# An attention and mixture-of-experts block: leftover combines on GpSimd, products and key norms moved, down products behind the value products

### What is the reference?

```python
x = L0_attn_x                                   # (4, 1024, 256)
xn = _layernorm(x, axis=-1)
s = _L0_attn_ref(xn, w_qkv, b_qkv, w_out, b_out)          # 16 heads of 16, causal softmax
g = _silu(_L0_ffn_ref(xn, w_gate_router, w_gate_proj, w_up_proj, w_down_proj))
x = x + s * g
# inside the expert part:
topk_scores, topk_idx = jax.lax.top_k(scores, 2)
topk_probs = jax.nn.softmax(topk_scores, axis=-1)
hidden = jax.nn.silu(gate) * up
out = jnp.einsum('bsef,edf,bse->bsd', hidden, w_down_proj, weights)
```

### What was edited?

The combines and most of the silus that are left over at the end of the chunks run on GpSimd for all batches but the last, ahead of the scatter of the next batch. The first half of the query-key product is made before the last normalisations, the second half after the first low part of the attention, and the two other norm groups come after the transpose of the largest key. Four value tiles are projected ahead of the last value product of the batch. The four transfers of the shift rows are two, each to two partitions. In a chunk the down product comes after the value product, and the copy of its result is at the start of the next chunk on VectorE.

```diff
 # SyncE: load_shift
-                    for side in range(SIDES):
-                        rows_of = slice((2 * quad + side) * 2 * NT, (2 * quad + side + 1) * 2 * NT)
-                        for n in range(2):
-                            at = side * HALF + SROWS + n
-                            sp.dma_start(q_stack[i][at:at + 1].bitcast(F32), shift[n][rows_of].bitcast(F32)).then_inc(stack_loaded[i], 16)
+                    rows_of = slice(SIDES * quad * 2 * NT, SIDES * (quad + 1) * 2 * NT)
+                    for n in range(2):
+                        at = slice(SROWS + n, 2 * HALF, HALF)
+                        sp.dma_start(q_stack[i][at].bitcast(F32), shift[n][rows_of].bitcast(F32)).then_inc(stack_loaded[i], 16)
 # GpSimd
+                def combine(b, t):
+                    pool.wait_ge(comb_done, NT * b + t)
+                    pool.wait_ge(gathered[t % SECONDS], 16 * TOPK * (NT // SECONDS * b + t // SECONDS + 1))
+                    nc.gpsimd.tensor_scalar(ffn[:, t, :], ffn[:, t, :], prob[:, b % 2, 0, t:t + 1], None, ALU.mult).then_inc(comb_step, 1)
+                    pool.wait_ge(comb_step, NT * b + t + 1)
+                    nc.gpsimd.tensor_scalar(second[:, t % SECONDS], second[:, t % SECONDS], prob[:, b % 2, 1, t:t + 1], None,
+                                            ALU.mult).then_inc(comb_scaled, 1)
+                    pool.wait_ge(comb_scaled, pooled_combines(b, t))
+                    nc.gpsimd.tensor_tensor(ffn[:, t, :], ffn[:, t, :], second[:, t % SECONDS], ALU.add).then_inc(comb_done, 1)
+
+                def silu(b, t):
+                    pool.wait_ge(ffn_done, NT * b + t)
+                    pool.wait_ge(comb_act, NT * b + t + 1)
+                    nc.gpsimd.tensor_scalar(act_out[:, t % 2], act_out[:, t % 2], 1.0, None, ALU.add).then_inc(act_raised, 1)
+                    pool.wait_ge(act_raised, pooled_silus(b, t))
+                    nc.gpsimd.tensor_tensor(ffn[:, t, :], ffn[:, t, :], act_out[:, t % 2], ALU.mult).then_inc(ffn_done, 1)
...
                     if b + 1 < B:
+                        for t in range(combines(b)[0], NT):
+                            combine(b, t)
+                        for t in range(combines(b)[1], NT - 2):
+                            silu(b, t)
                         scatter(b + 1)
 # TensorE
                         if t == 1:
-                            norms(b, K_NORM_FIRST)
+                            norms(b, K_NORM_FIRST[:1])
                         if t == 2:
                             across_keys(b)
+                            norms(b, K_NORM_FIRST[1:])
...
+                        if c >= PV_LAG:
+                            weigh_values(b, c - PV_LAG)
                         if 0 <= i - 3 < NTILES:
                             down(b, i - 3)
-                        if c >= PV_LAG:
-                            weigh_values(b, c - PV_LAG)
...
-                    for g in range(BCHUNKS - PV_LAG, BCHUNKS):
+                    for g in range(BCHUNKS - PV_LAG, BCHUNKS - 1):
                         weigh_values(b, g)
                     if b + 1 < B:
-                        for t in range(NT):
+                        for t in range(V_BANKS):
+                            project_values(b + 1, t)
+                    weigh_values(b, BCHUNKS - 1)
+                    if b + 1 < B:
+                        for t in range(V_BANKS, NT):
                             project_values(b + 1, t)
 # ScalarE
                             if b:
-                                for t in range(tanhs(b - 1), NT):
+                                for t in range(combines(b - 1)[0], NT):
                                     out_tanh(b - 1, t)
...
                     if b + 1 < B:
+                        for t in range(tanhs(b), combines(b)[0]):
+                            out_tanh(b, t)
+                        act.wait_ge(pv_done, BCHUNKS * (b + 1))
                         for t in range(NT):
                             read_values(b + 1, t)
 # VectorE
-                    product(b, 0)
-                    product(b, 1).then_inc(products_done, 1)
                     for t in range(NT + 1):
+                        if t == 1:
+                            largest_key(b)
                         if b and t < NT:
                             attn_low_part(b - 1, t)
-                        if t == 1:
-                            largest_key(b)
+                        if t == 0:
+                            if b == 0:
+                                product(0, 0)
+                            product(b, 1).then_inc(products_done, 1)
...
                         i = c - ffn_start(b)
+                        if 0 <= i - 4 < NTILES:
+                            rows_out(b, i - 4)
                         if 0 <= i < NTILES:
                             rows_low(b, i)
...
-                        if 0 <= i - 3 < NTILES:
-                            rows_out(b, i - 3)
...
-                    for t in range(combines, NT):
-                        combine(b, t)
-                    for t in range(silus, NT):
-                        silu(b, t)
+                    if b + 1 == B:
+                        for t in range(combines(b)[0], NT):
+                            combine(b, t)
+                        for t in range(combines(b)[1], NT):
+                            silu(b, t)
                     normalise(b, 2)
                     normalise(b, 3)
                     if b + 1 < B:
                         for n in range(QKF):
                             qk_low_part(b + 1, n)
+                        for t in (NT - 2, NT - 1):
+                            dve.wait_ge(ffn_done, NT * b + t)
+                            silu(b, t)
                         tile_owners(b + 1)
+                        product(b + 1, 0)
```

More of the change, by code:

```diff
@@ L55 @@
 SIDES = 2
-LOADS = 2 * PAIRS * SIDES + 2 * SIDES
+LOADS = 2 * SIDES * PAIRS + 2
 QK_BANKS = 4
@@ L116, in tanhs, with combines, pooled_combines, pooled_silus @@
     return max(0, BCHUNKS - tanh_chunk(b))
+def combines(b):
+    return max(0, BCHUNKS - combine_chunk(b)), max(0, BCHUNKS - combine_chunk(b) - 2)
+def pooled_combines(b, t):
+    return sum(NT - combines(n)[0] for n in range(b)) + t + 1 - combines(b)[0]
+def pooled_silus(b, t):
+    return sum(NT - 2 - combines(n)[1] for n in range(b)) + t + 1 - combines(b)[1]
 def masks_before(g, late):
@@ L265, in build @@
         comb_step, comb_done, comb_act, ffn_done = sem("comb_step"), sem("comb_done"), sem("comb_act"), sem("ffn_done")
+        comb_scaled, act_raised = sem("comb_scaled"), sem("act_raised")
         stack_loaded = [sem("stack_loaded0"), sem("stack_loaded1")]
@@ L1357, in _ @@
                     late_masks(b, BSTEPS - 1)
-                    combines = min(NT, BCHUNKS - combine_chunk(b))
-                    silus = max(0, BCHUNKS - combine_chunk(b) - 2)
                     for half in range(NC):
```

### What does the profiler show before the change?

The page is one execution under the profiler, slowest core; times in us unless marked ns, Lnnn a source line. Parts: engine busy times, 40 slices in busy tenths (PEclk is TensorE's granted clock), DMA queues, the critical chain, the costliest instruction groups (busy, mean ns, idle before and its releaser), DMA issues.

```text
span 728.0 us, 14287 instructions
## 1 busy us (share of the span) xinstructions
PE 608.8 (84%) x4526; PEld 377.7 (52%) x4526; DVE 396.8 (54%) x1250; ACT 441.5 (61%) x776; POOL 238.7 (33%) x369
## 2 busy tenths in 40 slices
PE   0763999998965999999887799999897599999967
PEld 0641655553754655554566455554385455555336
DVE  6671465545685346453787145553758434443476
ACT  2543777778341777778642467778835277777931
POOL 6471212127273121216356021113717312111630
PEclk9985999999988799999998699999989879999987
DMA  9349865623247867442317749452314666634231
GB/s 297 116 127 182 134 126 109 132 62 95 88 121 130 148 168 145 99 98 76 115 66 155 146 97 195 106 113 68 102 66 125 114 107 177 139 91 97 75 115 59
DMA packets 61325, 87.02 MB, mean 120 GB/s; under 512 B 10290, under 2 KB 50356, under 8 KB 61108
## 3 DMA queue, kind: packets, MB, share of 16 engines
q1 hardware_dynamic: 55092, 69.12, 43.0%
q0 software_dynamic: 6144, 16.79, 8.2%
HBM read 32.26 MB, written 27.66 MB: 82 GB/s over the span
## 4 chain that ended last, share of the span: by engine, by line
PE 66%; DVE 15%; ACT 6%; issue 6%; DMA 3%; SPq 2%; POOL 1%; ACTq 0%; POOLq 0%
PE ps L766 17%; PE ps L748 12%; PE ps L297 11%; PE ps L298 7%; PE ps L299 7%; PE ps L654 5%; ACT probs L954 3%; PE ps L677 3%; DVE qk_parts L1121 2%; DMA q_stack<-shift_low 1%; DVE attn L1260 1%; SPq L381 1%; DVE ffn L1215 1%; DVE products L1130 1%; DMA second<-y_rows,slot 1%
## 5 line engine op out<-in xcount | busy, mean ns | idle before, releaser
L954 ACT ACTIVATE probs<-ps 128x1024 f32<-128x1024 f32 x288 | 289.1, 1027 | 41.2 <-PE ps L748 41.0
L533 POOL TENSOR_SCALAR_AFFINE_SELECT probs<-probs 128x256 f32<-128x256 f32 (+1 forms) x168 | 71.9, 442 | 341.6 <-ACT probs L954 341.0
L766 PE MATMUL ps<-probs,values 128*32 128x512 f32 (+3 forms) x1536 | 161.3, 516 | 13.0 <-ACT probs L954 8.2
L748 PE MATMUL ps<-q_stack,k_stack 50*128 50x512 f32 (+3 forms) x768 | 122.1, 408 | 13.9 <-DMA q_stack<-shift_low 9.3
L1184 DVE TENSOR_TENSOR xst_lo<-ps,xst_hi 128x256 fp32r<-128x256 f32 x92 | 39.1, 425 | 120.7 <-ACT xst_hi L904 120.4
L748 PEld LDWEIGHTS ps<-q_stack,k_stack 50*128 50x128 f32 x768 | 61.6, 195 | 60.1 <-ACT probs L954 30.5
L514 POOL DMA_INDIRECT xs_rows<-tokens,slot x64 | 66.8, 1043 | 66.9 <-DVE slot L1108 48.6
L904 ACT ACTIVATE xst_hi<-ps 128x256 fp32r<-128x256 f32 x92 | 35.4, 385 | 69.5 <-PE ps L654 69.5
L1198 DVE TENSOR_TENSOR ht_lo<-ps,ht_hi 96x128 fp32r<-96x128 f32 x92 | 26.4, 287 | 82.7 <-ACT ht_hi L916 82.7
L654 PEld LDWEIGHTS ps<-ident,xs 128*128 128x128 f32 x184 | 19.8, 150 | 85.5 <-issue 85.5
L766 PEld LDWEIGHTS ps<-probs,values 128*32 128x32 f32 x1536 | 35.6, 110 | 48.4 <-issue 24.7
(11 more groups left out here) (168 smaller groups left out, 1120.0 us busy)
## 6 DMA issues: line engine op xcount, KB each, us to landing
q_stack<-qk_parts SPq DMA_DIRECT2D x96, 128.0 KB
k_stack<-qk_parts SPq DMA_DIRECT2D x96, 128.0 KB
xs<-xs_rows SPq DMA_DIRECT2D x92, 128.0 KB, 3.2
y_rows<-y SPq DMA_DIRECT2D x92, 128.0 KB, 1.8
tokens<-in_x SPq DMA_DIRECT2D x4, 1024.0 KB, 5.5
res<-in_x SPq DMA_DIRECT2D x4, 1024.0 KB, 5.4
out<-ffn SPq DMA_DIRECT2D x16, 256.0 KB, 2.9
xs_rows<-second SPq DMA_DIRECT2D x1, 2944.0 KB, 18.7
```

The source lines that it names most:

```text
L533: last = nc.gpsimd.affine_select(out=diagonal, in_=diagonal, compare_op=ALU.is_ge, fill=0.0, base=0, pattern=[[0, diagonal.shape[1]], [1, ...
L748: last = nc.tensor.matmul(ps[:, 2 * (n % 2) + side, col:col + q1 - q0], ks[at, p, j * P:(j + 1) * P], qs[at, p, q0:q1], start=True, stop=True)
L766: last = nc.tensor.matmul(ps[VW * h:VW * (h + 1), 4 + q0 // CH, q0 % CH:q0 % CH + q1 - q0], values[:, j, quad * QUAD + h, :], prob_slot(2 ...
L954: nc.scalar.activation(prob_slot(n), ps[:, 2 * (n % 2):2 * (n % 2) + 2, :], ACT.Exp).then_inc(exp_done, 1)
```

### How fast was the old version?

| what | value |
|---|---|
| time, median of 3 runs | 731.71 us (730.23 to 736.47) |
| profiled execution: its time, its span | 729.88 us, 728.0 us |
| TensorE matmul busy | 608.8 us (84%) |
| VectorE, ScalarE, GpSimd busy | 396.8, 441.5, 238.7 us |
| copy of y by VectorE (L1204), 92 times | 411 ns each |
| addition of the residual on GpSimd (L540), 24 times | 732 ns each |
| TensorE on the chain that ended last | 66% |

### What was predicted before the run?

TensorE was taken to set the pace in the expert tiles, and waits in the chain to cost time at the batch boundaries. 731.7 plus 24 for the tiles less 14 for the boundaries gave about 741 us, range 712 to 758.

### What happened to the run time?

The kernel now needs 4.9% more time.

The changed kernel takes 767.57 us (median of 4 runs, 766.6 to 770.21) against 730.97 us before (median of 4 runs): a ratio of 1.0491, 95% interval 1.0440 to 1.0541, so about 36 us slower. The profiled execution took 766.85 us with a span of 765.1 us.

The account below looks back on a forecast made before the run.

Parts of the forecast that it names:

- The copy loses its cover: Expert tiles: only two transposes (0.20 us) cover the copy of y; net 0.26 us per tile, 24 us slower.
- VectorE copies at once after the down product: Expert tiles: from the last down matmul's modelled end, copy (411 ns) and 0.25 us hand-over need 0.66 us.
- The boundaries win 14 us: Batch boundaries: shorter normalisation wait, moved key-query products and fewer shift issues make 16 us, of which 14 are kept.
- the leftovers on GpSimd: Three batch boundaries: about 8 us of TensorE's 11.1 us wait for VectorE's normalisation goes.
- the products and the shift issues: Batch boundaries: half the key-query products leave the chain three times, 3.4 us; two shift issues go four times, 4.7 us.
- The value tiles ahead bring little: Batch ends: their second half waits for ScalarE to read the first, which waits for the last value product.
- The way to the other side: Copy of y hidden, 0.20 us per tile won, boundaries paid in full: about 702 us; faster by over 1% 0.32.

### Why was the prediction wrong: the lost cover was right, the copy's place on VectorE was left out?

**The main cause.** The move of the down product behind the value product, with the copy of its result at the start of VectorE's next chunk, costs 45 us: with that move alone undone the kernel took 722.29 us instead of 767.57. It has two halves, both of which make the next gate product wait for the copy of y out of the PSUM bank that both products write. With the rest of the change in place and neither half the kernel took 722.3 us, with only the new order on TensorE 750.6, with only the copy's later place on VectorE 747.6, with both 767.6. So the order costs 28 us alone, the later copy 25 us alone, and 17 us on top of the order. By the intervals of these times each of the three is known to some 7 us.

The traces agree, if starts are compared. In the 88 tiles whose transposes stand directly ahead of the gate product, the time from the one start to the other sums up to 18.9 us with neither half, 68.7 us with only the new order, 43.3 us with only the later copy and 79.0 us with both.

The Trainium skill, page "PSUM — Partial Sum Buffer", section "PSUM bank collisions raise a hardware error", says that two engines must not touch the same bank and partitions at once, even in different columns; by that the wait cannot be removed by giving the down product other columns of the bank. No run here tried it.

**"The copy loses its cover": right, and nearly right in size.** The forecast was an old wait of 0.20 us won and a new one of 0.46 us, net 0.26 us per tile and 24 us in all. With the new order and the copy at its old place the kernel lost 28.3 us, 0.31 per tile. Both waits were put too small, the new one more so. TensorE's view of waits counts the old one in 48 tiles only:

```profile
PE ps L297 <- DVE hidden L1194: 10.6, 48, 0.4
```

By starts it was 20 us: from the transposes of the hidden rows to the next matmul passed 42.8 us in 92 tiles before, and 22.8 us with the new order. The new wait was 49.8 us by starts (68.7 less 18.9), 0.54 per tile. The forecast let the two transposes begin at the modelled end of the last down matmul; in a chunk with the new order they began 0.16 us ahead of it (494.51 against 494.67), so they cover less.

**"VectorE copies at once after the down product": this step failed.** The sum took the copy as starting at the end of the last down matmul, and put what stands ahead of it on VectorE at nothing, without a reason. The change also put the copy at the start of the next chunk, and in the traces VectorE gets to it only behind the rest of the chunk before: a piece of the next batch's layer norm and, in some chunks, a copy of head results. With the old order on TensorE and only the copy moved, it stood in one chunk behind a layer norm operation of 0.40 us, ended at 495.47 and let the gate product go at 495.72. The last batch, after which no layer norm comes, lost 1.7 us by the move, the others 7.3 to 11.8. With the new order it is the same: from the first transposes to the start of the last copy the batches took 106.2, 105.7, 106.3 and 101.6 us in the changed kernel, and 100.2, 100.8, 101.3 and 101.1 us with the copy at its old place.

The forecast was 10 us slower, and 36 us were measured. Of the 26 us between them 4 are the cover (28 against 24), 17 the copy's later place and 5 the boundaries. Of the 17, the traces show 10 as a later gate product (79.0 less 68.7); where the others lie was not traced.

**"The boundaries win 14 us": the sign was right, the size too large.** The change without the moved down product was 9 us faster than before (ratio 0.9882, 0.9822 to 0.9942). The term that was over-sized is the leftovers on GpSimd, put at 8 us: with them back on VectorE the kernel took 724.34 us instead of 722.29, 2 us that the intervals don't resolve, and the three boundaries together took 227.7 us instead of 223.0 in one execution each. What the trace after shows is where such a gain can go. At the first boundary GpSimd has four combines and four silus to do; in the timeline of the kernel after:

```profile
212.84 0.18 DVE L1152 CAST slot<-slot_f 128x16 int32<-128x16 f32 x1
...
218.44 0.74 POOL L567 TENSOR_TENSOR ffn<-ffn,act_out 128x256 f32<-128x256 f32 x1
219.34 1.28 POOL L529 DMA_INDIRECT xs_rows<-tokens,slot  x1 [0.16 <-issue]
...
242.20 0.27 DVE L1224 SCALAR_TENSOR_TENSOR shift_low<-ps,shift_high 128x128 fp32r<-128x128 f32 x1
...
246.04 0.55 SPq L396 DMA_DIRECT2D q_stack<-shift_high  x1
```

VectorE had the slots ready at 213.0, so the scatter started 6.3 us late behind the leftovers, where before it went at once when the slots came (idle 12.53 us waiting for them). The shift was ready at 242.5, but its transfers are queued behind the row loads, which wait for the scatter, and went at 246.0. The wait for the normalisation was shortened and another chain took over. Two runs with the old order on TensorE bear this out: with the leftovers on GpSimd the shift transfers of this boundary went 2.2 us after the shift was ready (231.59 against 229.35), with the leftovers on VectorE at once (230.43 against 230.40), and the boundary took 73.0 us instead of 74.3. At the second and third boundary, with two combines and two silus each, the slots came after the leftovers, and the scatter held up little or nothing. In these two executions the leftovers on GpSimd gave 6 us there; why the medians differ by 2 us only stays open. With the leftovers back the rest was by time still worth 7 us (731.04 to 724.34), near the 8 us forecast for the products and the shift issues, but the three boundaries of one execution show 1 us of it (228.7 to 227.7); where the others lie stays open too.

**"The value tiles ahead bring little"** was not tested by itself.

**The way to the other side** named in the forecast, a copy that stays hidden, did not come: the gate product waited 48.3 us for it. Its 702 us do not follow from the forecast's own terms either: 731.7 less 18 for the old wait less 16 for the boundaries is about 697.

### What carries over to other kernels?

When two products share a buffer, list what the engine does between the write of one, its eviction and the write of the other, in both directions: moving one of them closes a gap on one side and opens it on the other. Then look at the evicting engine's own order too: a copy placed one line later stands behind everything that line brings, and here a wait of some 0.5 us in each of 92 tiles cost more than the boundaries, tidied three times, gave back.

### What did the runs show of the hardware?

- The four heads of a value product, each of which writes 32 of the 128 partitions, overlap on TensorE: cut by heads, two heads took 1.05 us, as long as all four in one go (1.06 us), and the value products' busy time rose from 162.8 to 230.6 us; cut by columns it was 175.1. The Trainium skill, page "TensorEngine Tiling (Array Packing)", section "Key Properties", says that different tiles of the array can run their matmuls in parallel; the trace agrees.
- A wait can hide behind a modelled end. With only the copy moved to its later place on VectorE, TensorE's view counted 10.3 us of waiting for it, and the time was 25 us longer; by starts the gate products came 24 us later. The two transposes are drawn as 0.44 us long, but where nothing holds the next matmul it starts 0.20 us after them. The Trainium skill, page "Perfetto Trace Analysis", section "Tensor Engine Instruction (MATMUL, LD_WEIGHTS)", says that the profiler estimates the end of a TensorE instruction from its size; the rows agree. Distances between starts are safer than the idle times.
- On GpSimd a multiplication of 128x256 elements by a column took 0.93 us and an addition 0.73 us, so one combine of three operations took 2.9 us from start to start (202.19 to 205.05); VectorE before made it in two, of 373 and 484 ns.
